# Attention with rotated keys on eight cores: the bias moved between two transposes, rotations and logarithms moved in their queues

## The chip, the cores and the metric

One Trainium2 chip, all eight of its cores, one launch. Each core computes 256 of the 2048 rows of the output. The metric is the device time of the slowest core in microseconds. The cores do not exchange anything; each has its own copy of x and of the weights. They share the chip's power, which shows in the clock granted to TensorE.

## What is computed

One attention layer with rotary positions and a distance bias, then a feed-forward product with the signs of a weight, each followed by a layer norm. The part that matters:

```
qkv = (x @ qkv_w.T).reshape(Bb, Ss, 3, H, D)        # H = 16 heads, D = 64, S = 2048, model 128
q, k = _rope(q, c, s), _rope(k, c, s)
scores = jnp.einsum('bhqd,bhkd->bhqk', q, k) * SCALE
kb = -p * jnp.log1p(a * dist)                       # p, a: one number a head
attn = jax.nn.softmax(scores + kb[None], axis=-1)
out = jnp.einsum('bhqk,bhkd->bhqd', attn, v)
x = _layernorm(x + out @ out_w.T)
x = _layernorm(x + x @ sign(weight).T)
```

All arrays are f32.

## The kernel before

**Tiling.** The 16 heads go in 8 pairs, the 256 rows of a core in two tiles of 128. A pair with one tile of rows is a unit; there are 16 units, numbered u = 0 to 15, and pair u // 2 belongs to unit u. A unit has two steps, i = 2u and 2u + 1, one for each half of the 2048 keys. A step has scores of two heads, h = 0 and 1.

**A step.** TensorE writes the scores of a step into the four banks of sc_ps (`score(i)`, L408, eight matmul records). VectorE adds the bias of each head and keeps a running minimum (`bias(i, h)`, L585, reading the table toe), and after the second step of a unit it forms the maximum of each head (`maximum`, L593). There is one set of score banks: `score(i)` waits until both biases of step i - 1 are done (`pe.wait_ge(biased, 2 * i)`).

**A unit.** ScalarE takes the exponential of each head (L779). VectorE turns each 32 x 32 square of the result (`turn_squares(u, h)`, L607, 2.3 us), and the SyncE queue moves the squares into pM with 16 DMAs (`move(u)`, L284), in two parts of eight, of which each has a semaphore (moved[u % 2][part]). TensorE multiplies by V (`times_v(u)`, L428), ScalarE copies the output (L787), TensorE projects it (`project_out`, L438), and VectorE adds it to y (`residual`, L626).

**What runs beside it.** Projections of later pairs are placed between these steps in the order of the table that `loop_jobs` gives: in unit u up to two V jobs (L379), two K jobs (L375), and a Q job (L372) in odd units. Each job fills one of three general banks, and ScalarE empties it (L717, L743, L740). K jobs end with unit 8. GpSimd applies the rotation to the keys of a pair (L354 to L358), in two halves, and needs for it a copy of the keys with rows exchanged; `rotate(queue, pair)` (L244) issues the four DMAs that make it, from ScalarE's queue or from SyncE's. It waits for the keys (proj_out) and for the rotation of the pair before (k_added). The table of a head's bias is a logarithm over distances (`logarithm(n)`, L766, 2.1 us), in a ring of three tables toe0 to toe2. The table of head n may be written when head n - 3 is done, and `bias` waits for it with `dve.wait_ge(logged, n + 3)`.

**The order in the loop.** Every engine runs its instructions in the order in which they are written here. In its pass u of the loop TensorE does times_v(u), score(2u+6), the jobs, project_out(u), score(2u+7). VectorE does, in its pass u, bias and maximum of step 2u+5, both transposes of unit u+2, the bias of step 2u+6, the reciprocal and residual(u). ScalarE does exponential(u+2, 0), the copy of the output, exponential(u+2, 1), and then, in odd units, logarithm(u+4), the copies of the jobs, logarithm(u+5); in even units the copies and then the rotation of pair (u+6)//2. Ahead of the loop the groups FILL[0] to FILL[4] of jobs are spread between the first steps.

**The opening.** VectorE reduces the angles (L530 to L541), ScalarE takes sines (L749 to L754), VectorE makes cosines of them (L551 to L557), TensorE spreads both over the partitions (jobs TC, TS and TQ, L385 to L390), and ScalarE copies them into the tables. The first pair's projections Q, QR, K and KR (with rows exchanged) run in the same time. FIRST and OPENING (L61 to L63) give the order of these jobs.

Of the kernel before, what the change touches and what calls it, by code (L numbers as in the profile page):

```python
# [18 lines left out]
Q = S // CORES  # L19
# [4 lines left out]
W = S // 4  # L24
# [9 lines left out]
UNITS = NPAIR * QT  # L34
# [23 lines left out]

FIRST = [("Q", 0), ("QR", 0)] + [(kind, 0, c) for c in range(4) for kind in ("K", "KR")]  # L61
TABLES = [("TC", 0), ("TS", 0), ("TC", 1), ("TS", 1), ("TQ",), ("TC", 2), ("TS", 2), ("TC", 3), ("TS", 3)]
OPENING = FIRST[:8] + TABLES + FIRST[8:]  # L63

# [22 lines left out]
def layer(nc, a):  # L87
    with ExitStack() as ctx:
# [9 lines left out]
        xT = sb("xT", [P, S])  # L98
# [145 lines left out]
        def rotate(queue, pair):  # L244
            queue.wait_ge(proj_out, all_keys_out(pair))

            queue.wait_ge(k_added, 2 * (pair - 1))
            for r in range(4):
                src = r ^ 1
                queue.dma_start(rot[32 * r:32 * r + 32],  # L250
                                raw[pair % K_RING][32 * src:32 * src + 32]).then_inc(rot_in[0], 16)
# [3 lines left out]
        @block.sync  # L255
        def _(sp):
            sp.dma_start(freq_c[:], a["freqs"][:, :]).then_inc(angle_in, 16)
            for to, name in ((a_all, "bias_a"), (p_all, "bias_p")):
                sp.dma_start(to[:], bass.AP(tensor=a[name].tensor, offset=a[name].offset, ap=[[0, P], [1, H]])
                             ).then_inc(small_in, 16)  # L260
            for c in range(4):

                sp.dma_start(sel[32 * c:32 * c + 32].rearrange("p (g w) -> p g w", g=4),
                             bass.AP(tensor=a["ident"].tensor, offset=a["ident"].offset,
                                     ap=[[P, 32], [0, 4], [1, 32]])).then_inc(sel_in, 16)
            sp.dma_start(wk[:, P:2 * P], a["wkT"][:, P:2 * P]).then_inc(wk1_in, 16)
            sp.dma_start(wq[:, P:2 * P], a["wqT"][:, P:2 * P]).then_inc(wk1_in, 16)
            sp.dma_start(ident[:], a["ident"][:, :]).then_inc(ident_in, 16)

            def distances(c0, c1):  # L270
                row = a["distances"][0:1, c0:c1]
                return sp.dma_start(dist[:, c0:c1], bass.AP(tensor=row.tensor, offset=row.offset,
                                                            ap=[[1, P], [1, c1 - c0]]))

            def move(u):

                if u >= UNITS - 1:
                    return
                sp.wait_ge(squares, 2 * u + 2)
                if u >= 2:  # L280
                    sp.wait_ge(pv_done, u - 1)
                for r in range(4):
                    for i in range(4):
                        sp.dma_start(pM[32 * r:32 * r + 32, u % 2, :, i].rearrange("p h n q -> p h (n q)"),  # L284
                                     prob_all[32 * i:32 * i + 32, u % 2, :, MV * r:MV * r + MV]
                                     ).then_inc(moved[u % 2][r // 2], 16)

            distances(HALF, TOE).then_inc(near_in, 16)
            for h in range(2):
                sp.dma_start(wv_rows[D * h:D * h + D], a["wv"][:, h::2, :]).then_inc(wv_in, 16)  # L290
            distances(0, HALF).then_inc(far_in, 16)
            sp.dma_start(wk[:, 2 * P:], a["wkT"][:, 2 * P:]).then_inc(wk_in, 16)
            sp.dma_start(wq[:, 2 * P:], a["wqT"][:, 2 * P:]).then_inc(wk_in, 16)
            for h in range(2):
                sp.dma_start(wo[D * h:D * h + D], a["wo"][:, h::2, :]).then_inc(wo_in, 16)
            sp.dma_start(y[:], a["xq"].rearrange("(t p) d -> p t d", p=P)).then_inc(y_in, 16)

            for half in range(2):
                sp.wait_ge(proj_out, keys_out(1, half))
                sp.wait_ge(k_first, 2 * half + 2)  # L300
                for r in range(4):
                    src = r ^ 1
                    sp.dma_start(half_of(rot, half)[32 * r:32 * r + 32],
                                 half_of(raw[1], half)[32 * src:32 * src + 32]).then_inc(rot_in[half], 16)
            move(0)
            move(1)
            for u in range(UNITS):
                move(u + 2)
                if u == 0:
                    rotate(sp, 3)  # L310


            sp.wait_ge(k_added, 2 * (NPAIR - 1))
            sp.wait_ge(k_first, 4)
            sp.dma_start(fw_raw, a["ffnT"][:, :]).then_inc(fw_in, 16)
            for t in range(QT):
                sp.wait_ge(y_done, t + 1)
                sp.dma_start(a["out"][P * t:P * t + P], y_fin[:, t, :]).then_inc(y_out, 16)
            sp.wait_ge(y_out, 16 * QT)
# [41 lines left out]
        def _(pe):  # L361
# [99 lines left out]
                nc.tensor.matmul(sc_ps[:, t, 0:DM], x1T[:, t, :], sgn, start=True, stop=True).then_inc(ffn_done, 1)  # L461

            pe.wait_ge(w_first_in, 16)
            pe.wait_ge(xqT_in, 16)
            for job in OPENING:
                if job[0] == "K":
                    pe.wait_ge(xT_in[job[2]], 16)
                if job == TABLES[0]:

                    pe.wait_ge(proj_out, 4)  # L470
                    for _ in range(3):
                        nc.tensor.matmul(sc_ps[:, 3], w_first[:, 0], xT[:, 0:W], start=True, stop=True)
                    pe.wait_ge(sel_in, 64)
                    pe.wait_ge(sel_done, 2)
                    pe.wait_ge(cosines, 6)
                    pe.wait_ge(sines, 6)
                project(job)
# [41 lines left out]
        def _(dve):  # L519
# [82 lines left out]
            def turn_squares(u, h):  # L602
# [3 lines left out]
                dve.wait_ge(exp_done, 2 * u + h + 1)  # L606
                vec.transpose(prob[u % 2][h], prob[u % 2][h]).then_inc(squares, 1)  # L607

            def invert(u):
                if u >= UNITS:  # L610
                    return
                r = u % RING
                dve.wait_ge(exp_done, 2 * u + 2)
                if u >= RING:
                    dve.wait_ge(y_added, 2 * (u - RING + 1))
                vec.reciprocal(inv_sum[:, r, :], row_sum[:, r, :]).then_inc(inv_done, 1)
# [21 lines left out]
            for u in range(-1, UNITS):  # L638
                for h in range(2):
                    bias_and_maximum(2 * u + 5, h)  # L640
                for h in range(2):
                    turn_squares(u + 2, h)
                for h in range(2):
                    bias_and_maximum(2 * u + 6, h)
                invert(u + 2)
                if 0 <= u < UNITS - 3:
                    residual(u, 0)
                    residual(u, 1)
# [50 lines left out]
        def _(act):  # L699
            sca = nc.scalar  # L700
            act.dma_start(ang, a["positions"][:, :]).then_inc(angle_in, 16)
            act.dma_start(w_first, a["w_first"][:, :, :]).then_inc(w_first_in, 16)
            act.dma_start(xqT[:], a["xqT"][:, :]).then_inc(xqT_in, 16)
            for c in range(4):
                act.dma_start(xT[:, W * c:W * c + W], a["xT"][:, W * c:W * c + W]).then_inc(xT_in[c], 16)

            def empty(job):
                n = number[job]
# [34 lines left out]
                        sca.activation(keys_of(to, job[2]), bank, ACT.Copy).then_inc(proj_out, 1)  # L743

            sca.preload_act_table_set("trig_and_small")
            for job in OPENING[:4]:
                empty(job)
            act.wait_ge(angles, 1)
            sca.activation(half_s, ang, ACT.Sin, scale=0.5).then_inc(sines, 1)  # L749
# [2 lines left out]
                rows = slice(32 * c, 32 * c + 32)  # L752
                sca.activation(tq_rhs[rows, Q + WQ * c:Q + WQ * c + WQ], ang[rows, W:EXT], ACT.Sin).then_inc(sines, 1)
            sca.activation(sin_q, ang, ACT.Sin).then_inc(sines, 1)  # L754
            for job in OPENING[4:]:
                empty(job)
            sca.preload_act_table_set("natural_log_exp_and_others")

# [67 lines left out]
            logarithm(3)  # L826
            for job in FILL[3][4:]:
                empty(job)
            rotate(act, 2)
            for job in FILL[4]:  # L830
                empty(job)
            logarithm(4)
            for job in loop_job[0]:
                empty(job)
            for u in range(UNITS):
                exponential(u + 2, 0)
                copy_output(u)
                if u == UNITS - 1:
                    row_away(0)
                exponential(u + 2, 1)  # L840
                if u % 2:
                    logarithm(u + 4)
                if u:
                    for job in loop_job[u]:
                        empty(job)
                if u % 2:
                    logarithm(u + 5)
                elif u and (u + 6) // 2 < NPAIR:
                    rotate(act, (u + 6) // 2)
                if u == UNITS - 3:  # L850
                    turned_away(0)
                    turned_away(2)
                if u == UNITS - 2:
                    turned_away(4)
                    turned_away(6)
                    sca.preload_act_table_set("sqrt_and_others")
                    deviation(0, 1)
# [57 lines left out]
```

## Time and profile before

| | |
|---|---|
| time, median of 3 runs | 289.87 us (289.52 to 291.32) |
| the profiled execution | 290.45 us |
| its span on the slowest core (core 5) | 288.7 us |
| spans of the eight cores | 282.0 to 288.7 us |
| mean granted clock of TensorE, by core | 0.815 to 0.853 |
| TensorE busy | 254.5 us (88%) |
| VectorE busy | 192.0 us (67%) |
| ScalarE busy | 160.4 us (56%) |
| GpSimd busy | 117.4 us (41%) |

PE stands for TensorE, DVE for VectorE, ACT for ScalarE, POOL for GpSimd, SP for SyncE. SPq and ACTq are the queues' own issuing of DMAs. A clock of 1.00 is TensorE's full clock of 2.4 GHz, 0.50 is 1.2 GHz. In rows of the timeline the number in square brackets is how long the engine was idle ahead of the instruction, and what released it. An f32 matmul leaves two records of the trace.

### The profile page before, as it was taken

The page shows a single profiled execution, that of the slowest core. Times are in us where ns is not written, and L with a number is a line of the kernel's source. Part 1 is how long each engine was busy: PE and PEld are TensorE (multiplying, and loading weights), DVE is VectorE, ACT ScalarE, POOL GpSimd, SP SyncE. Part 2 cuts the span into 40 slices and gives each one's busy share as a digit, 9 for nine tenths or more (in the row PEclk, how much of TensorE's full clock was granted, in tenths as well). Part 3 has the DMA queues.
Part 4 walks back from the last instruction along what each step waited for, and adds up shares of the span by engine and source line. Part 5 has one row for each costly group of instructions (what it writes and reads, how often), then busy time and mean ns, then how long its engine had stood idle before and what let it go on. Part 6 is the DMA issues. An engine that isn't in the chain of part 4 may idle for free.

```text
span 288.7 us, 4720 instructions; the slowest of 8 cores (282.0 to 288.7 us)
## 1 busy us (share of the span) xinstructions
PE 254.5 (88%) x1762; PEld 161.7 (56%) x1762; DVE 192.0 (67%) x297; ACT 160.4 (56%) x205; POOL 117.4 (41%) x56
## 2 busy tenths in 40 slices
PE   0999899969579999959999999999969797969991
PEld 0534346327346666637575757575647474746980
DVE  4928649754757687276858685867685867674255
ACT  1088878938308572476549654964574345343541
POOL 1800049705960398069507940695079300000000
PEclk9998888868868888868888888888877888698996
DMA  4993051899487986978398869785987584838100
GB/s 135 270 238 64 1 125 42 191 236 222 98 195 161 218 175 146 225 161 191 90 222 210 183 141 222 193 209 138 223 207 174 128 193 116 197 74 209 38 3 18
DMA packets 26599, 45.33 MB, mean 157 GB/s; under 512 B 5712, under 2 KB 8912, under 8 KB 25808
## 3 DMA queue, kind: packets, MB, share of 16 engines
q1 hardware_dynamic: 24608, 37.39, 56.1%
q10 hardware_dynamic: 1968, 7.64, 11.0%
q8 instruction: 14, 0.23, 0.3%
q14 instruction: 9, 0.07, 0.1%
HBM read 5.16 MB, written 0.13 MB: 18 GB/s over the span
## 4 chain that ended last, share of the span: by engine, by line
PE 57%; DVE 10%; ACT 8%; issue 7%; POOL 5%; SPq 5%; ACTq 3%; DMA 3%; DVEq 0%; POOLq 0%
PE o_ps L428 18%; PE sc_ps L408 16%; PE g_ps L375 8%; PE g_ps L379 8%; ACT prob_t L779 4%; SPq L284 4%; DVE prob_t L585 4%; ACTq L250 3%; DVE prob_t L607 2%; DMA rot_t<-raw_t 2%; POOL raw_t L358 2%; POOL raw_t L354 2%; POOL rot_t L355 2%; DVE prob_t L537 2%; PE g_ps L438 2%
## 5 line engine op out<-in xcount | busy, mean ns | idle before, releaser
L585 DVE CUSTOM_DVE_ANT_0 prob_t<-sc_ps,toe_t 128x1024 f32<-128x1024 f32 x64 | 76.4, 1212 | 35.6 <-PE sc_ps L408 35.6
L779 ACT ACTIVATE prob_t<-prob_t,neg_max_t,neg_p_t 128x2048 f32<-128x2048 f32 x30 | 62.7, 2090 | 58.3 <-DVE neg_max_t L593 35.5
L408 PE MATMUL sc_ps<-raw_t 64*128 64x512 f32 x256 | 81.0, 760 | 14.0 <-DVE neg_max_h_t L585 13.9
L607 DVE STREAM_TRANSPOSE prob_t<-prob_t 128x2048 f32<-128x2048 f32 x30 | 68.9, 2310 | 30.6 <-ACT prob_t L779 30.6
L354 POOL TENSOR_TENSOR raw_t<-raw_t,rope_t_t 128x1152 f32<-128x1152 f32 x14 | 37.0, 2642 | 101.0 <-DMA rot_t<-raw_t 75.3
L428 PEld LDWEIGHTS o_ps<-pM_t,v_t 128*64 128x64 f32 x1024 | 65.4, 155 | 15.1 <-issue 14.0
L428 PE MATMUL o_ps<-pM_t,v_t 128*64 128x128 f32 x1024 | 69.7, 303 | 0.0
L408 PEld LDWEIGHTS sc_ps<-raw_t 64*128 64x128 f32 x256 | 28.1, 227 | 41.2 <-issue 39.8
L379 PEld LDWEIGHTS g_ps<-wv_t,xM_t 128*128 128x128 f32 x256 | 36.4, 218 | 19.3 <-issue 19.3
L379 PE MATMUL g_ps<-wv_t,xM_t 128*128 128x128 f32 x256 | 39.5, 310 | 0.0
L375 PE MATMUL g_ps<-xT_t,wk_t 128*128 128x512 f32 x56 | 34.5, 721 | 3.8 <-ACT v_t L717 2.9
L358 POOL TENSOR_TENSOR raw_t<-raw_t,rot_t 128x1152 f32<-128x1152 f32 x14 | 36.9, 2632 | 1.1
L355 POOL TENSOR_TENSOR rot_t<-rot_t,rope_t_t 128x1152 f32<-128x1152 f32 x14 | 37.0, 2642 | 0.0
L766 ACT ACTIVATE toe_t<-dist_t,a_all_t 128x2176 f32<-128x2176 f32 (+2 forms) x18 | 34.0, 1901 | 0.0
L743 ACT ACTIVATE raw_t<-g_ps 128x512 f32<-128x512 f32 x31 | 18.4, 596 | 14.2 <-PE g_ps L375 9.8
L717 ACT ACTIVATE v_t<-g_ps 128x512 f32<-128x512 f32 x32 | 18.5, 593 | 11.8 <-PE g_ps L379 11.6
L375 PEld LDWEIGHTS g_ps<-xT_t,wk_t 128*128 128x128 f32 x56 | 10.7, 225 | 10.0 <-issue 5.2
L626 DVE SCALAR_TENSOR_TENSOR y_t<-g_ps,inv_sum_t,y_t 128x128 f32<-128x128 f32 x32 | 11.1, 347 | 7.6 <-PE g_ps L438 6.9
L438 PEld LDWEIGHTS g_ps<-wo_t,o_sb_t 64*128 64x128 f32 x64 | 5.7, 209 | 9.4 <-issue 8.8
L787 ACT ACTIVATE o_sb_t<-o_ps 128x128 f32<-128x128 f32 x16 | 4.3, 271 | 11.8 <-PE o_ps L428 11.8
L438 PE MATMUL g_ps<-wo_t,o_sb_t 64*128 64x128 f32 x64 | 8.6, 348 | 2.0 <-ACT v_t L717 1.1
L593 DVE TENSOR_SCALAR neg_max_t<-neg_max_h_t,p_all_t 128x1 f32<-128x1 f32 x32 | 8.7, 273 | 1.2
(96 smaller groups left out, 131.9 us busy)
## 6 DMA issues: line engine op xcount, KB each, us to landing
pM_t<-prob_t SPq DMA_DIRECT2D x240, 128.0 KB, 2.4
rot_t<-raw_t ACTq DMA_DIRECT2D x20, 288.0 KB, 5.9
rot_t<-raw_t SPq DMA_DIRECT2D x8, 144.0 KB, 2.7
rot_t<-raw_t SPq DMA_DIRECT2D x4, 288.0 KB, 4.5
xT_t<-xT ACTq DMA_DIRECT2D x4, 256.0 KB, 6.6
dist_t<-distances SPq DMA_DIRECT2D x1, 576.0 KB, 10.1
v_t<-wv SPq DMA_DIRECT2D x2, 256.0 KB, 10.4
dist_t<-distances SPq DMA_DIRECT2D x1, 512.0 KB, 12.7
```

The lines of the kernel that those rows point to most:

```text
L354: nc.gpsimd.tensor_tensor(r, r, half_of(cos_t, half), ALU.mult).then_inc(pool_step, 1)
L355: nc.gpsimd.tensor_tensor(t, t, half_of(sin_t, half), ALU.mult).then_inc(pool_step, 1)
L358: nc.gpsimd.tensor_tensor(r, r, t, ALU.add).then_inc(k_added, 1)
L375: mm = nc.tensor.matmul(bank, w, xT[:, W * job[2]:W * job[2] + W], start=True, stop=True)
L379: mm = nc.tensor.matmul(bank[:, P * i:P * i + P], xM[:, P * n:P * n + P], wv[:, P * job[1]:P * job[1] + P], start=True, stop=True)
L408: mm = nc.tensor.matmul(sc_ps[:, 2 * h + c], k[rows, qt, HALF:HK], k[rows, half, W * c:W * c + W], start=True, stop=True)
L428: mm = nc.tensor.matmul(o_ps[D * h:D * h + D, 0:P], v_sb[pair % V_RING][:, n, D * h:D * h + D], pM[:, u % 2, h, :, n, :], start=(n == 0), ...
L438: nc.tensor.matmul(general(("O", u, h))[:, 0:DM], o_sb[u % 2][rows, :], wo[rows, u // 2, :], start=True, stop=True).then_inc(out_done, 1)
L585: vec.tensor_tensor_reduce(prob[u % 2][h][:, HALF * half:HALF * half + HALF], sc_ps[:, 2 * h:2 * h + 2].rearrange("p a b -> p (a b)"), toe ...
L607: vec.transpose(prob[u % 2][h], prob[u % 2][h]).then_inc(squares, 1)
L766: sca.activation(toe[n % TOE_RING][:, c0:c1], dist[:, c0:c1], ACT.Ln, scale=a_all[:, n:n + 1], bias=1.0).then_inc(logged, 1)
L779: sca.activation(to, source, ACT.Exp, bias=neg_max[:, u % 2, h:h + 1], scale=neg_p[:, 2 * (u // 2) + h:2 * (u // 2) + h + 1], accum_out=ro ...
```

## The change

The arithmetic is the same, and so is the set of instructions but for three matmuls. What moves:

1. On VectorE, in passes 1 to 11, the second transpose of unit u+2 stands behind both biases of step 2u+6.
2. On ScalarE, in odd units from 1, logarithm(u+4) stands behind the copies of the unit's jobs, next to logarithm(u+5). logarithm(4) moves from ahead of the loop into unit 0.
3. rotate(act, 2) stands behind the three copies of FILL[4]. rotate(sp, 3) stands in the middle of move(2), behind eight of its 16 DMAs.
4. In the opening K and KR of the first quarter go ahead of Q and QR, and their input xT is loaded ahead of xqT. ScalarE takes the sines behind two copies instead of four. Three matmuls that only kept TensorE busy ahead of the tables are gone.

```diff
-FIRST = [("Q", 0), ("QR", 0)] + [(kind, 0, c) for c in range(4) for kind in ("K", "KR")]
+FIRST = [("K", 0, 0), ("KR", 0, 0), ("Q", 0), ("QR", 0)] + [(kind, 0, c) for c in (1, 2, 3) for kind in ("K", "KR")]
...
                 for r in range(4):
+                    if u == 2 and r == 2:
+
+                        rotate(sp, 3)
                     for i in range(4):
...
             for u in range(UNITS):
                 move(u + 2)
-                if u == 0:
-                    rotate(sp, 3)
...
                 if job == TABLES[0]:
-
-                    pe.wait_ge(proj_out, 4)
-                    for _ in range(3):
-                        nc.tensor.matmul(sc_ps[:, 3], w_first[:, 0], xT[:, 0:W], start=True, stop=True)
                     pe.wait_ge(sel_in, 64)
...
+            def between(u):
+
+                return 0 < u < UNITS - 4
+
...
-                for h in range(2):
-                    turn_squares(u + 2, h)
+                turn_squares(u + 2, 0)
+                if not between(u):
+                    turn_squares(u + 2, 1)
                 for h in range(2):
                     bias_and_maximum(2 * u + 6, h)
+                if between(u):
+                    turn_squares(u + 2, 1)
...
-            act.dma_start(xqT[:], a["xqT"][:, :]).then_inc(xqT_in, 16)
             for c in range(4):
                 act.dma_start(xT[:, W * c:W * c + W], a["xT"][:, W * c:W * c + W]).then_inc(xT_in[c], 16)
+                if c == 0:
+                    act.dma_start(xqT[:], a["xqT"][:, :]).then_inc(xqT_in, 16)
...
-            for job in OPENING[:4]:
+            for job in OPENING[:2]:
                 empty(job)
...
             for job in FILL[3][4:]:
                 empty(job)
-            rotate(act, 2)
             for job in FILL[4]:
                 empty(job)
-            logarithm(4)
+            rotate(act, 2)
...
-                if u % 2:
-                    logarithm(u + 4)
-                if u:
+                if u == 0:
+                    logarithm(4)
+                else:
                     for job in loop_job[u]:
                         empty(job)
                 if u % 2:
+                    logarithm(u + 4)
                     logarithm(u + 5)
```

**ScalarE, unit 1.** From the copy of the output of unit 1 to its last logarithm, before. L779 is the exponential, L766 the logarithm of a head into one of the tables toe, L717 a copy of a V job, L743 of a K job, L740 of the Q job.

```order
L787 ACTIVATE o_sb1_t<-o_ps 128x128
L779 ACTIVATE prob_t,row_sum_t<-prob_t,neg_max_t,neg_p_t 128x2048
L766 ACTIVATE toe2_t<-dist_t,a_all_t 128x2176
L717 ACTIVATE v1_t<-g_ps1 128x512
L743 ACTIVATE raw1_t<-g_ps2 128x512
L717 ACTIVATE v1_t<-g_ps0 128x512
L743 ACTIVATE raw1_t<-g_ps1 128x512
L740 ACTIVATE raw1_t<-g_ps2,q_scale_t 128x2x128
L766 ACTIVATE toe0_t<-dist_t,a_all_t 128x2176
```

The same stretch of the changed kernel, whose line numbers are six higher:

```order
L793 ACTIVATE o_sb1_t<-o_ps 128x128
L785 ACTIVATE prob_t,row_sum_t<-prob_t,neg_max_t,neg_p_t 128x2048
L723 ACTIVATE v1_t<-g_ps1 128x512
L749 ACTIVATE raw1_t<-g_ps2 128x512
L723 ACTIVATE v1_t<-g_ps0 128x512
L749 ACTIVATE raw1_t<-g_ps1 128x512
L746 ACTIVATE raw1_t<-g_ps2,q_scale_t 128x2x128
L772 ACTIVATE toe2_t<-dist_t,a_all_t 128x2176
L772 ACTIVATE toe0_t<-dist_t,a_all_t 128x2176
```

The logarithm into toe2, that of head 5, has moved from ahead of the five copies to behind them. Units 3, 5 and 7 have the same form.

**VectorE, its pass 1.** From the maxima of step 7 to the reciprocal, before. L607 is the transpose, L585 the bias (two rows each), and the toe in it is the table that it reads.

```order
L593 TENSOR_SCALAR neg_max_t<-neg_max_h_t,p_all_t 128x1
L607 STREAM_TRANSPOSE prob_t<-prob_t 128x2048 x2
L585 ISA prob_t,neg_max_h_t<-sc_ps,toe1_t 128x1024
L585 ISA neg_max_h_t 128x1
L585 ISA prob_t,neg_max_h_t<-sc_ps,toe2_t 128x1024
L585 ISA neg_max_h_t 128x1
L616 RECIPROCAL inv_sum_t<-row_sum_t 128x2
```

The same in the changed kernel:

```order
L591 TENSOR_SCALAR neg_max_t<-neg_max_h_t,p_all_t 128x1
L605 STREAM_TRANSPOSE prob_t<-prob_t 128x2048
L583 ISA prob_t,neg_max_h_t<-sc_ps,toe1_t 128x1024
L583 ISA neg_max_h_t 128x1
L583 ISA prob_t,neg_max_h_t<-sc_ps,toe2_t 128x1024
L583 ISA neg_max_h_t 128x1
L605 STREAM_TRANSPOSE prob_t<-prob_t 128x2048
L618 RECIPROCAL inv_sum_t<-row_sum_t 128x2
```

The second transpose has moved behind both biases. The second bias reads toe2, the table whose logarithm moved on ScalarE.

**ScalarE, the opening.** From the loads to the last sine, before. L743 and L740 are copies of the first jobs, L749 to L754 the sines.

```order
L703 DMA xqT_t<-xqT 128x256
L705 DMA xT_t<-xT 128x512 x4
L745 ACT_TABLE_LOAD
L740 ACTIVATE raw_t<-sc_ps,q_scale_t 128x2x128
L740 ACTIVATE rot_t<-sc_ps,q_scale_t 128x2x128
L743 ACTIVATE raw_t<-sc_ps 128x512
L743 ACTIVATE rot_t<-sc_ps 128x512
L749 ACTIVATE prob_t<-prob_t 128x576
L753 ACTIVATE prob_t<-prob_t 32x64 x4
L754 ACTIVATE prob_t<-prob_t 128x576
```

And in the changed kernel:

```order
L709 DMA xT_t<-xT 128x512
L711 DMA xqT_t<-xqT 128x256
L709 DMA xT_t<-xT 128x512 x3
L751 ACT_TABLE_LOAD
L749 ACTIVATE raw_t<-sc_ps 128x512
L749 ACTIVATE rot_t<-sc_ps 128x512
L755 ACTIVATE prob_t<-prob_t 128x576
L759 ACTIVATE prob_t<-prob_t 32x64 x4
L760 ACTIVATE prob_t<-prob_t 128x576
L746 ACTIVATE raw_t<-sc_ps,q_scale_t 128x2x128
L746 ACTIVATE rot_t<-sc_ps,q_scale_t 128x2x128
```

The two copies that need q_scale now stand behind the sines, and the first quarter of xT is loaded ahead of xqT.

## Rows read from the trace of the kernel before

**Rows 1.** Windows, core 5: busy us and count per engine, clock, DMA share, GB/s.

```profile
84.50:99.20 14.70, 14.45 (x107) 9.62 (x106) 10.59 (x15) 11.10 (x12) 0.70 (x1) 0.80 0.83 190
...
113.10:131.80 18.70, 15.76 (x110) 9.96 (x108) 10.51 (x15) 10.95 (x12) 7.97 (x4) 0.76 0.85 187
...
145.70:160.30 14.60, 14.35 (x110) 9.49 (x108) 10.51 (x15) 10.99 (x12) 6.65 (x3) 0.81 0.91 211
160.30:174.40 14.10, 14.03 (x107) 9.12 (x106) 10.59 (x15) 7.04 (x9) 9.07 (x4) 0.81 0.73 167
...
218.40:232.30 13.90, 11.90 (x104) 8.37 (x102) 10.48 (x15) 5.73 (x7) 8.08 (x4) 0.81 0.67 158
```

**Rows 2.** Timeline of unit 5: start us, length us, engine, line, operation.

```profile
152.76 2.10 ACT L766 ACTIVATE toe_t<-dist_t,a_all_t 128x2176 f32<-128x2176 f32 x1
...
156.24 1.22 DVE L585 CUSTOM_DVE_ANT_0 prob_t<-sc_ps,toe_t 128x1024 f32<-128x1024 f32 x1
...
157.45 0.47 ACT L740 ACTIVATE raw_t<-g_ps,q_scale_t 128x256 f32<-128x256 f32 x1
...
157.83 2.10 ACT L766 ACTIVATE toe_t<-dist_t,a_all_t 128x2176 f32<-128x2176 f32 x1
158.02 2.31 PE L408 MATMUL sc_ps<-raw_t 64*128 64x512 f32 x8
```

**Rows 3.** The page's DMA issues, then one issue from the chain of waits.

```profile
pM_t<-prob_t SPq DMA_DIRECT2D x240, 128.0 KB, 2.4
...
79.29 0.59 SPq L284
```

**Rows 4.** Scores after a wait: two rows of the timeline, one window.

```profile
61.58 3.50 PE L408 MATMUL sc_ps<-raw_t 64*128 64x512 f32 x8 [1.41 <-DVE neg_max_h_t L585]
...
229.96 2.39 PE L408 MATMUL sc_ps<-raw_t 64*128 64x512 f32 x8 [2.00 <-DVE neg_max_h_t L585]
...
80.00:84.00 4.00, 2.95 (x8) 1.16 (x8) 1.58 (x5) 0.00 (x0) 3.92 (x2) 0.62 0.90 209
```

**Rows 5.** Timeline: the rotations of pairs 2 and 3 and the stall in unit 3.

```profile
81.52 2.61 POOL L358 TENSOR_TENSOR raw_t<-raw_t,rot_t 128x1152 f32<-128x1152 f32 x1
...
86.16 2.10 ACT L779 ACTIVATE prob_t<-prob_t,neg_max_t,neg_p_t 128x2048 f32<-128x2048 f32 x1 [9.87 <-DVE neg_max_t L593]
...
90.83 3.45 SPq L250 DMA_DIRECT2D rot_t<-raw_t  x4
...
111.71 2.62 POOL L358 TENSOR_TENSOR raw_t<-raw_t,rot_t 128x1152 f32<-128x1152 f32 x1
...
119.28 2.10 ACT L779 ACTIVATE prob_t<-prob_t,neg_max_t,neg_p_t 128x2048 f32<-128x2048 f32 x1 [8.19 <-issue]
...
126.24 2.07 PE L375 MATMUL g_ps<-xT_t,wk_t 128*128 128x512 f32 x2 [2.94 <-ACT v_t L717]
```

**Rows 6.** Timeline of units 9 and 10: V jobs and scores.

```profile
209.54 2.42 PE L379 MATMUL g_ps<-wv_t,xM_t 128*128 128x128 f32 x16
...
214.81 3.64 PE L408 MATMUL sc_ps<-raw_t 64*128 64x512 f32 x8 [1.57 <-DVE neg_max_h_t L585]
...
222.74 2.39 PE L408 MATMUL sc_ps<-raw_t 64*128 64x512 f32 x8
```

**Rows 7.** Timeline of the opening.

```profile
12.83 0.75 DVE L541 TENSOR_SCALAR prob_t<-prob_t 128x576 f32<-128x576 f32 x1
...
16.41 0.70 ACT L749 ACTIVATE prob_t<-prob_t 128x576 f32<-128x576 f32 x1
...
16.60 2.84 PE L472 MATMUL sc_ps<-xT_t,raw_t 128*128 128x512 f32 x6
...
17.15 0.76 DVE L551 TENSOR_TENSOR prob_t<-prob_t 128x576 f32<-128x576 f32 x1 [2.52 <-ACT prob_t L749]
...
19.48 1.20 PE L390 MATMUL sc_ps<-prob_t,sel_t 32*128 32x512 f32 x4
```

**Rows 8.** Timeline of core 3, a score at full clock.

```profile
198.74 1.99 PE L408 MATMUL sc_ps<-raw_t 64*128 64x512 f32 x8 [1.21 <-DVE neg_max_h_t L585]
```

More of the change, by code:

```diff
@@ L463, in _ @@
             pe.wait_ge(w_first_in, 16)
-            pe.wait_ge(xqT_in, 16)
             for job in OPENING:
+                if job == ("Q", 0):
+                    pe.wait_ge(xqT_in, 16)
                 if job[0] == "K":
@@ L754, in _ @@
             sca.activation(sin_q, ang, ACT.Sin).then_inc(sines, 1)
-            for job in OPENING[4:]:
+            for job in OPENING[2:]:
                 empty(job)
```

## The prediction

> **What bounds the kernel now.** I read the windows by unit first, then the chain of work that ended last, the timeline of one unit, and the waits. A unit u is one step of the loop of 16, counted from the start of its times_v. The windows [rows 1] show TensorE (PE) busy for 14.35 of 14.60 us in unit 5 and 14.03 of 14.10 in unit 6, at a granted clock of 0.81: units 1 to 8 are bound by PE, and no wait of VectorE (DVE), ScalarE (ACT) or the queues ends last there. Two kinds of place differ. In unit 3 (18.70 us) PE is short 2.94 us. In units 9 to 12 the key projections are gone and PE waits for the bias: unit 10 has 11.90 busy of 13.90. Ahead of the loop a serial stretch of angles, sines and tables holds PE back until 19.48 us.
>
> So an edit can gain in the opening, in unit 3 and in units 9 to 12, and anything that makes PE wait in units 1 to 8 costs its full length.
>
> **Logarithms behind the copies, the largest term.** In odd units pair (u+3)/2 starts, and its second head needs the table of logarithm(u+4): bias(2u+6, 1) waits for logged of n+3, n = u+4, and score(2u+7) waits for both biases of step 2u+6. Before, this logarithm ran right behind the second exponential. In unit 5 it ran from 152.76 to 154.86, and the bias that reads it began at 156.24, behind two transposes: the wait cost nothing. In the changed order the same logarithm stands behind five copies, so in the place that logarithm(u+5) has now: the copy of Q starts at 157.45, and the next logarithm runs from 157.83 to 159.93 [rows 2]. PE produces those five banks at its own pace, so the copies can't come earlier: V, K, V, K, Q end on PE at 157.4 whatever ACT does. The bias then runs from 160.0 to 161.2, and score(2u+7), which began at 158.02, begins at about 161.3: **+3.3 us**. It happens in units 1, 3, 5 and 7, together **+13.2**.
>
> What queues behind it on DVE: the second transpose of unit u+2 (2.3 us), the reciprocal and the residual. The transpose ends 17.8 us into the unit instead of 9.5. Move u+2 needs 16 issues 0.6 us apart and 2.4 us to land [rows 3], some 12.4 us, so it is complete 30 us after the start of unit u, and times_v(u+2) comes at 18 + 14 = 32: still covered, by under 2 us.
>
> **PE restarts slowly after such a wait.** Eight score records take 2.39 us in the loop. After a wait of 1.41 us they took 3.50, and at 80 to 84 us, after the longest wait of the loop, the clock was 0.62 [rows 4], that is part at 1.2 GHz. One wait of 2.00 us cost nothing (2.39). A wait of 3.3 us lies among those that cost, so I take +1.2 us in each of the four units, **+4.8**, with 0 and 5.3 as ends.
>
> **Rotations of pairs 2 and 3.** Before, rotate(3) stood on SP behind all 16 copies of move(2): issued from 90.83, and POOL finished pair 3 at 114.33. ACT had come to rotate(4) at about 111.1, waited for k_added and then issued, which is the 8.19 us ahead of the exponential at 119.28; an undisturbed rotation costs it 4.8. The excess of 3.3 us reached PE as 2.94 us of idleness and a slow restart [rows 5]. That is unit 3 at 18.70 instead of 14.60: **-4.1**. Now rotate(3) is issued after eight copies. It must still wait for pair 2, whose last addition ended at 84.13. Moving rotate(2) behind three copies makes pair 2 about 1.5 us later, so relative to the present times SP issues rotate(3) at about 86 instead of 90.83, and pair 3 ends near 109.5, ahead of 111.1. The second half of move(2) is about 3.5 us later and lands near 97, ahead of times_v(2) at 99.2 [rows 1]. If pair 3 were late again, up to 3.3 us of that stall would come on top, but only in unit 3. logarithm(4) (2.1 us) moves into the 9.87 us in which ACT waits for the next maximum, and costs nothing; without that gap it would delay the exponential by its own length.
>
> **Bias between the squares.** In units 1 to 11 both biases of step 2u+6 now run ahead of the second transpose. Units 2, 4, 6 and 8 are bound by PE and give nothing. In unit 10 the score ends at 225.13, the two biases would end at 227.6, PE has finished project_out at 227.96, since it then waits 2.00 us, and score(27) begins there and not at 229.96 [rows 4, 6]: **-2.0**. Units 9 and 11 carry a logarithm: in unit 9 the last V job ends on PE at 211.96, copy, logarithm and bias take 0.6 + 2.1 + 1.3, and the score starts at 216.0 and not at 214.81; unit 11 has the same form. **+2.4** for the two. Unit 12 keeps its order.
>
> **The opening.** The angles are ready at 13.58. The half sine ran at 16.41, behind four copies that waited for q_scale; now it runs at once, and only two copies, which need no q_scale, stand ahead of it. DVE's wait of 2.52 us ahead of its square falls away [rows 7], so the cosines, which release the table matmul at 19.48, are ready near 16.9. PE must have finished its eight projections too: they ended where the three extra matmuls began, 16.60, and the first one now waits for xT, some 0.5 us longer. The first table matmul starts near 17.0 instead of 19.48: **-2.4**, between -1.2 (xT late) and -2.8. From there to unit 0 the chain shifts as a whole; the distances have landed long before. The three matmuls removed kept PE busy for 2.84 us in a gap that no longer exists, so they cost nothing. The Trainium skill, TensorE: Matmul & The Clock Gate, Part 1, says that the array is throttled by default and activity releases it, which speaks against taking warm-up matmuls out: by it the tables would run at half clock, if a gap is left; without a gap the sum stands as it is.
>
> **Sum.** -2.4 + 13.2 + 4.8 - 4.1 - 2.0 + 2.4 = +11.9. The profiled execution spans 288.7 us and took 290.45, against a median of 289.87, so it is an ordinary one. 289.87 + 11.9 = 301.8, taken as **302 us**.
>
> **Rivals.**
> - *The forecast, slow restarts in most of the four units:* 302 us, chance 0.58; own range 299.5 to 304.5.
> - *The waits, but PE keeps its clock:* 302 - 4.8 = 297 us. For it: the wait of 2.00 us. Against: the other two. Chance 0.20.
> - *The moves become late.* In odd units the second transpose is 8.3 us later, and in even units the transfer of the rotation falls on the first half of the move. If part 0 of a move lands after 24.6 us, the bias of the next even unit is late; it decides from about 2 us of lateness. Price about 1 to 2 us in each of three pairs: 306 us. For it: the cover is under 2 us. Chance 0.12.
> - *The clock rises (the other side).* On core 3 the granted clock was 1.00 for a time, where the eight score records take 1.99 us and not 2.39 [rows 8]. There the bias is what holds PE back (a wait of 1.21 us), which the new order takes away. If PE's waits brought that clock about, an even unit would shrink by about 2.1 us and an odd one by 1.9, 15 us over units 1 to 8: 287 us. It needs six of the eight units to come out under 290. Against: units 9 to 12 have such waits already and unit 10 still shows 0.81. The Trainium skill, same page and part, describes a current limiter at 13/16 once three cores of a die run dense matmuls, held while the load lasts; by it looser work could free the clock, and the rows at 0.81 agree with its level. Chance 0.06, the rest of it partial (294 to 298).
> - *The late logarithm is hidden, so nothing much changes:* it would need the last copy done by about 8 us into the unit, and it ends at 12.2. Then -2.4 - 4.1 - 2.0 = 281 us. Chance 0.04.
>
> **Numbers.** The range takes in the three slower cases, the clock kept and a part of the clock raised: 295 to 306.5. About 1% is what a measurement of this kernel can tell from none. Slower by over 1%: 0.90, the three slower cases, since even the lowest of them is 7 us above the present time. Faster: 0.07, the hidden logarithm and half of the raised clock; within 1%: 0.03, where the clock rises over part of the loop and gives back what the waits take.
>
> **What would show it.** Right: on ACT in units 1, 3, 5, 7 two logarithms side by side behind the copies; on DVE a bias that waits about 6 us for ACT's logarithm; PE waiting over 3 us ahead of every second score, then records of over 3 us; odd units of 18 to 19 us, even ones of 14; unit 3 without its own stall; the first table matmul at 17.0. Wrong: odd units of 14.6, or a clock of 1.00 through units 2 to 8.

## The result, and the profile after

The changed kernel takes 306.28 us (median of 4 runs, 305.31 to 309.57) against 290.04 us beside it: a ratio of 1.055, 95% interval 1.046 to 1.064. It is slower, as forecast (302 us, range 295 to 306.5), by 16 us and not by 12. The ratios leave out executions in which the two dies ran at different clocks and took different times; the medians do not. The profiled execution spans 303.5 us, 14.8 more than before.

The windows by unit, core 5, to be read against [rows 1]; columns as there:

```profile
79.30:97.90 18.60, 15.23 (x109) 9.62 (x108) 10.57 (x15) 11.32 (x12) 8.96 (x5) 0.78 0.55 123
...
112.30:131.60 19.30, 15.94 (x108) 9.89 (x108) 10.57 (x15) 11.21 (x12) 11.70 (x5) 0.74 0.70 162
...
146.20:165.50 19.30, 15.93 (x108) 9.88 (x108) 10.56 (x15) 11.21 (x12) 11.26 (x5) 0.74 0.69 162
165.50:180.10 14.60, 14.60 (x107) 9.82 (x106) 10.58 (x15) 7.04 (x9) 4.38 (x2) 0.76 0.68 158
...
231.00:242.30 11.30, 11.30 (x104) 8.12 (x102) 10.09 (x14) 5.73 (x7) 6.70 (x3) 0.87 0.76 178
...
274.10:283.40 9.30, 9.30 (x104) 8.74 (x102) 4.19 (x9) 6.59 (x9) 0.00 (x0) 0.81 0.58 135
283.40:290.50 7.10, 7.10 (x88) 6.55 (x86) 1.99 (x5) 1.79 (x4) 0.00 (x0) 0.81 0.00 0
```

Unit 5 went from 14.60 to 19.30 us. Unit 6, whose work is the same, went from 14.10 to 14.60, all of it PE busy: it begins before the clock is back. Unit 10 fell from 13.90 to 11.30. The last two rows are units 13 and 14, which read as follows before:

```profile
262.70:270.50 7.80, 7.80 (x104) 7.34 (x103) 4.14 (x9) 6.17 (x9) 0.00 (x0) 1.00 0.64 150
270.50:276.50 6.00, 6.00 (x88) 5.54 (x88) 2.03 (x5) 1.91 (x5) 0.00 (x0) 1.00 0.00 0
```

Same work on this core, clock 1.00 before and 0.81 after. Not every core of the kernel before was so fast here: by the starts of their copies of the output, its cores 0 and 1 took 9.0 and 9.3 us for unit 13 and 7.1 for unit 14. The timeline of unit 5 after, to [rows 2]:

```profile
156.26 1.22 DVE L583 CUSTOM_DVE_ANT_0 prob_t<-sc_ps,toe_t 128x1024 f32<-128x1024 f32 x1 [3.08 <-DMA pM_t<-prob_t]
...
157.87 0.47 ACT L746 ACTIVATE raw_t<-g_ps,q_scale_t 128x256 f32<-128x256 f32 x1
...
158.24 4.10 ACT L772 ACTIVATE toe_t<-dist_t,a_all_t 128x2176 f32<-128x2176 f32 x2
...
160.37 1.23 DVE L583 CUSTOM_DVE_ANT_0 prob_t<-sc_ps,toe_t 128x1024 f32<-128x1024 f32 x1 [2.87 <-ACT toe_t L772]
...
161.75 3.78 PE L409 MATMUL sc_ps<-raw_t 64*128 64x512 f32 x8 [3.11 <-DVE neg_max_h_t L583]
...
165.46 5.31 PE L429 MATMUL o_ps<-pM_t,v_t 128*64 128x128 f32 x64
```

The clock of the same core while the score and the first part of the output product ran:

```profile
161.70:165.40 3.70, 3.65 (x8) 1.27 (x8) 2.77 (x4) 0.64 (x1) 3.70 (x3) 0.50 0.08 19
165.50:167.50 2.00, 2.00 (x21) 2.00 (x22) 1.80 (x4) 0.26 (x1) 1.92 (x2) 0.50 0.89 208
```

Read the timeline from below. The score waited 3.11 us for the bias, the bias waited for the logarithm, and the logarithm began when the copy of Q was done. The score then took 3.78 us instead of 2.39, and even the output product behind it took 5.31 instead of the 4.43 that it takes in the loop of the kernel before, as the clock was 0.50 until 167.5. The first row of the timeline is one that the sum did not have: the first bias waited 3.08 us for the first half of a move. Here the logarithm covers it.

The opening after, to [rows 7]:

```profile
8.16 3.75 PE L376 MATMUL sc_ps<-xT_t,raw_t 128*128 128x512 f32 x4 [8.16 <-DMA xT_t<-xT]
...
13.55 0.68 ACT L755 ACTIVATE prob_t<-prob_t 128x576 f32<-128x576 f32 x1 [1.00 <-DVE prob_t L539]
...
16.38 1.02 PE L376 MATMUL o_ps<-xT_t,raw_t 128*128 128x512 f32 x2
...
17.75 1.13 PE L391 MATMUL sc_ps<-prob_t,sel_t 32*128 32x512 f32 x4 [0.35 <-ACT rot_t L749]
...
24.86 1.99 PE L409 MATMUL sc_ps<-raw_t 64*128 64x512 f32 x8
```

The tables start at 17.75 and not at 19.48, a gap of 0.35 us without the three extra matmuls. The first score before, for comparison:

```profile
27.59 2.39 PE L408 MATMUL sc_ps<-raw_t 64*128 64x512 f32 x8
```

It started 2.73 us later than in the changed kernel and took 2.39 us instead of 1.99: core 5 had a clock of 0.81 there before and 1.00 after.

### The profile page after: what moved, and what is told of

Same layout as the page of the kernel before. It is cut to its first block, busy times and chain, and to the rows that moved or that the text cites. A ratio compares the mean times of both kernels' runs of the same rounds, so it can differ in the third digit from the quotient of the medians.

```text
span 303.5 us, 4708 instructions; the slowest of 8 cores (297.3 to 303.5 us)
## 1 busy us (share of the span) xinstructions
PE 256.1 (84%) x1756; PEld 164.9 (54%) x1756; DVE 192.4 (63%) x297; ACT 162.3 (53%) x205; POOL 116.2 (38%) x56
## 4 chain that ended last, share of the span: by engine, by line
PE 66%; DVE 10%; ACT 10%; issue 6%; DMA 3%; POOL 3%; ACTq 1%; DVEq 0%; POOLq 0%
PE o_ps L429 23%; PE sc_ps L409 22%; PE g_ps L380 9%; PE g_ps L376 7%; ACT toe_t L772 4%; DVE prob_t L583 4%; ACT prob_t L785 3%; DMA rot_t<-raw_t 2%; DVE prob_t L605 2%; DVE prob_t L535 2%; PE sc_ps L452 1%; DMA freq_c_t<-freqs 1%; PE g_ps L439 1%; POOL raw_t L359 1%; POOL raw_t L355 1%
## 5 line engine op out<-in xcount | busy, mean ns | idle before, releaser
L583 DVE CUSTOM_DVE_ANT_0 prob_t<-sc_ps,toe_t 128x1024 f32<-128x1024 f32 x64 | 77.3, 1219 | 62.7 <-PE sc_ps L409 31.3
L409 PE MATMUL sc_ps<-raw_t 64*128 64x512 f32 x256 | 84.4, 789 | 28.3 <-DVE neg_max_h_t L583 25.2
L429 PEld LDWEIGHTS o_ps<-pM_t,v_t 128*64 128x64 f32 x1024 | 69.7, 163 | 17.4 <-issue 16.3
L429 PE MATMUL o_ps<-pM_t,v_t 128*64 128x128 f32 x1024 | 74.0, 315 | 0.0
L409 PEld LDWEIGHTS sc_ps<-raw_t 64*128 64x128 f32 x256 | 29.0, 234 | 56.1 <-issue 51.9
L376 PE MATMUL g_ps<-xT_t,wk_t 128*128 128x512 f32 x56 | 31.5, 661 | 1.5 <-ACT wv_t L726 1.5
L749 ACT ACTIVATE raw_t<-g_ps 128x512 f32<-128x512 f32 x31 | 18.2, 598 | 9.0 <-PE g_ps L376 9.0
L376 PEld LDWEIGHTS g_ps<-xT_t,wk_t 128*128 128x128 f32 x56 | 9.8, 209 | 6.7 <-issue 2.7
L793 ACT ACTIVATE o_sb_t<-o_ps 128x128 f32<-128x128 f32 x16 | 4.3, 271 | 16.4 <-PE o_ps L429 16.4
L376 PE MATMUL sc_ps<-xT_t,raw_t 128*128 128x512 f32 x4 | 3.8, 1094 | 8.2 <-DMA xT_t<-xT 8.2
## 6 DMA issues: line engine op xcount, KB each, us to landing
dist_t<-distances SPq DMA_DIRECT2D x1, 576.0 KB, 12.1
```

The lines of the kernel that those rows point to most:

```text
L376: mm = nc.tensor.matmul(bank, w, xT[:, W * job[2]:W * job[2] + W], start=True, stop=True)
L409: mm = nc.tensor.matmul(sc_ps[:, 2 * h + c], k[rows, qt, HALF:HK], k[rows, half, W * c:W * c + W], start=True, stop=True)
L429: mm = nc.tensor.matmul(o_ps[D * h:D * h + D, 0:P], v_sb[pair % V_RING][:, n, D * h:D * h + D], pM[:, u % 2, h, :, n, :], start=(n == 0), ...
L583: vec.tensor_tensor_reduce(prob[u % 2][h][:, HALF * half:HALF * half + HALF], sc_ps[:, 2 * h:2 * h + 2].rearrange("p a b -> p (a b)"), toe ...
```

## Experiments

"Before beside it" is the kernel before, run on the same chip together with the experiment. By unit, times are the intervals between the starts of two copies of the output (L787 before), the interval of unit u from copy u to copy u + 1. The core is named each time.

**1. The logarithm put back in the changed kernel.**

```diff
                 if u == 0:
                     logarithm(4)
                 else:
+                    if u % 2:
+                        logarithm(u + 4)
                     for job in loop_job[u]:
                         empty(job)
                 if u % 2:
-                    logarithm(u + 4)
                     logarithm(u + 5)
```

> The changed kernel with one edit undone: logarithm(u+4) stands ahead of the copies again in odd units. Theory (the late logarithm costs the wait and the slow restart in units 1, 3, 5, 7 and some of it in 9 and 11): the odd units fall from about 19.3 us to under 15.5, PE no longer waits over 3 us ahead of the second score, and what is left are the gains of the other parts, so 278 to 284 us. Rival (the moves are what is late, since the bias waited 3.1 us for a transfer in unit 5, and the logarithm only hides it): odd units stay at 17 us or more and the time is 293 to 300 us.

Measured: 285.74 us, ratio 0.987 (0.981 to 0.993). The loss is gone, so it is the logarithm. But the gain is smaller than expected (278 to 284), and unit 5 on core 0 shows a part of the reason:

```profile
146.45 1.23 DVE L583 CUSTOM_DVE_ANT_0 prob_t<-sc_ps,toe_t 128x1024 f32<-128x1024 f32 x1 [3.22 <-DMA pM_t<-prob_t]
...
148.98 2.39 PE L409 MATMUL sc_ps<-raw_t 64*128 64x512 f32 x8 [0.52 <-DVE neg_max_h_t L583]
```

With the logarithm early, the late move is what is left: the bias waits 3.22 us for it, and 0.52 us of that reach PE. In unit 7 PE waited 0.62 us in the same way, and in unit 9 it waited 2.50 us for the bias, against 1.57 in the kernel before. Another part stands in the tail: on core 2, the slowest of this profile, times_v(14) waited 3.66 us for the last move (experiment 7 has such a row). The rival was right about the mechanism and wrong about its size.

**2. The logarithm alone, in the kernel before.**

```diff
-                if u % 2:
-                    logarithm(u + 4)
                 if u:
                     for job in loop_job[u]:
                         empty(job)
                 if u % 2:
+                    logarithm(u + 4)
                     logarithm(u + 5)
```

> The kernel before with the logarithm of odd units behind the copies, and nothing else. Theory: all of the loss is here. Four waits of 3.3 us (unit 3 has its own stall of 4.1 as well, of which the wait may hide part) and four restarts that cost about 2 us each, so units 1, 5 and 7 take about 19.4 us each instead of 14.6, and the time is 305 to 312 us. Rival (the loss needs the bias between the squares, which delays the moves): 292 to 298 us.

Measured: 311.03 us, ratio 1.071 (1.056 to 1.085). Both transposes run in their old order here, so the bias between them is not needed for the loss. Unit 5 on core 0:

```profile
159.73 4.10 ACT L766 ACTIVATE toe_t<-dist_t,a_all_t 128x2176 f32<-128x2176 f32 x2
161.86 1.22 DVE L585 CUSTOM_DVE_ANT_0 prob_t<-sc_ps,toe_t 128x1024 f32<-128x1024 f32 x1 [3.71 <-ACT toe_t L766]
...
163.24 3.78 PE L408 MATMUL sc_ps<-raw_t 64*128 64x512 f32 x8 [3.10 <-DVE neg_max_h_t L585]
```

The same wait of 3.1 us and the same 3.78 us behind it.

**3. Extra matmuls in the wait of the changed kernel.** They write a bank that ScalarE has emptied; nothing reads them.

```diff
                 project_out(u)
+                if u in (1, 3, 5, 7):
+                    q = ("Q", (u + 7) // 2)
+                    pe.wait_ge(proj_out, number[q] + 1)
+                    for _ in range(3):
+                        nc.tensor.matmul(general(q)[:], wk[:, P:2 * P], xT[:, 0:W], start=True, stop=True)
                 score(2 * u + 7)
```

> The changed kernel with three extra matmuls of 128x512 in units 1, 3, 5 and 7 while PE waits for the bias; their result is not read. Theory (of the 5.3 us that an odd and an even unit lost together, 3.3 is the wait and 2.0 the slow restart): the score after the wait takes 2.3 to 2.5 us and not 3.8, the output product after it 4.4 and not 5.2, the wait itself stays, and the time falls by 6 to 9 us to 297 to 300. Rival (the low clock comes from the power that the die draws, not from PE's idleness): the records stay long and the time stays within 2 us of 306.

Measured: 298.31 us (297.23 to 304.06, 6 runs). That is 3.2% above the kernel before beside it (289.18); the changed kernel, which did not run beside it, was 5.5% above its own. Unit 5 on core 0:

```profile
154.40 3.44 PE L512 MATMUL g_ps<-xT_t,wk_t 128*128 128x512 f32 x6
157.77 2.39 PE L409 MATMUL sc_ps<-raw_t 64*128 64x512 f32 x8
160.09 4.43 PE L429 MATMUL o_ps<-pM_t,v_t 128*64 128x128 f32 x64
```

The wait is about as long as before, now filled; score and product are back at 2.39 and 4.43. So the slow restart costs (3.78 - 2.39) + (5.31 - 4.43) = 2.3 us in unit 5. It is idleness that brings the half clock, not the power of the matmuls: with more work in the same place units 1 to 8 took 127.4 us on core 0, against 133.7 there in the changed kernel and 135.1 on its core 5. Cores 4 to 7 of this profile had a mean clock of 0.92 to 0.94 (core 0: 0.83), so part of the difference in the medians may be theirs.

**4. The bias between the transposes, alone.** The part of the diff on `between`, in the kernel before.

> The kernel before with both biases of step 2u+6 ahead of the second transpose in passes 1 to 11, and nothing else. Theory: units 2 to 8 stay at PE's own time, units 9 to 11 lose their waits for the bias of 1.6 to 2.0 us, so 284 to 288 us. Rival (the move starts two us later in every unit and times_v or the bias waits for it): no gain or up to 4 us slower, 289 to 294 us.

Measured: 288.36 us, ratio 0.999 (0.993 to 1.004): no difference that can be told. Theory and rival both hold, in different units. On core 0, units 10 and 11 took 12.0 and 13.2 us (15.1 and 15.0 in the profile before), but units 5 and 7 took 15.3 and 15.8 (14.3 and 14.5), with this ahead of the score in unit 5:

```profile
152.01 1.22 DVE L585 CUSTOM_DVE_ANT_0 prob_t<-sc_ps,toe_t 128x1024 f32<-128x1024 f32 x1 [3.55 <-DMA pM_t<-prob_t]
```

Unit 13 took 12.0 us on this core (9.0 before), since times_v(14) waited 2.77 us for the last move.

**5. The rotations and logarithm(4), alone.** Their part of the diff, in the kernel before.

> The kernel before with rotate(2), rotate(3) and logarithm(4) at their new places, and nothing else. Theory: pair 3 is ready before ScalarE comes to rotate(4), unit 3 falls from 18.7 to about 14.6 us and everything else stays: 284 to 287 us. Rival (the stall moves to another unit, since the second half of move(2) and pair 2 are later): the loss turns up in units 1 or 2 and the time is 288 to 291 us.

Measured: 288.03 us, ratio 0.993 (0.988 to 0.998). On core 5 the interval that holds the stall fell from 17.7 to 13.9 us. Its timeline, to [rows 5]:

```profile
86.13 3.44 SPq L250 DMA_DIRECT2D rot_t<-raw_t  x4
...
108.81 2.63 POOL L358 TENSOR_TENSOR raw_t<-raw_t,rot_t 128x1152 f32<-128x1152 f32 x1
...
111.90 4.11 ACTq L250 DMA_DIRECT2D rot_t<-raw_t  x4
```

Pair 3 is done at 111.44, under 0.5 us before ScalarE asks. On core 5 units 1 and 2 stayed without a wait, but the rival shows on other cores. On core 4, the slowest of this profile, unit 1 took 17.7 us instead of 14.6, since the second half of move(2) now comes late for times_v(2), which then also runs 1.3 us longer:

```profile
100.70 5.75 PE L428 MATMUL o_ps<-pM_t,v_t 128*64 128x128 f32 x64 [1.77 <-DMA pM_t<-prob_t]
```

Three more cores waited 0.2 to 1.3 us in that place, none in the kernel before. The median moved by 2.0 us and not by 4.1. Two things go with that: this new wait, and that the interval with the stall had been 14.6 to 18.0 us on the eight cores before, so not all had the whole stall.

**6. The opening, alone.**

> The kernel before with the new opening, and nothing else. Theory: the first score starts about 2.7 us earlier and that is kept to the end: 286 to 288 us. Rival (the change before unit 0 of 4.6 us in the changed kernel was mostly clock, which was 1.00 there for longer): the first score is 2.7 us earlier, and the end moves by 1 us or less or by over 4, as the clock falls.

Measured: 286.82 us, ratio 0.993 (0.988 to 0.998). The first score starts at 24.94 on core 5 (27.59 before), and the gain holds to the end. Of these 2.65 us the new order gives 1.7, as the tables start at 17.80 and not at 19.48. The other 1.0 us is clock: from there to the first score it took 7.14 us at 1.00, and 8.11 before at 0.81 (7.14 also on core 0 of the kernel before, which had 1.00). In the nine profiles with the new opening no core stood at 0.81 between 20 and 52 us, in the four with the old one 8 of 32 did; whether the opening brings that is not shown.

**7. Bias between the transposes in passes 10 and 11 only**, with experiment 1's edit: `return u in (10, 11)`.

> The changed kernel with logarithm(u+4) back ahead of the copies and the bias between the transposes in passes 10 and 11 alone. Theory (in odd units with K jobs the late second transpose makes the first half of the next move late, which cost about 0.5 to 1.3 us in units 5 and 7 and about 0.9 in unit 9): two to three us under the version with the logarithm put back and all passes changed, so 281 to 284 us. Rival (those passes cost nothing): 285 to 287 us, the same as that version.

Measured: 282.30 us, ratio 0.976 (0.968 to 0.983). This beats both kernels, and by about 1% the version of experiment 1, each taken against the kernel before beside it; the two intervals touch. Units 5, 7 and 9 are back at 14.3, 14.4 and 15.1 on core 0, and unit 10 keeps its 11.6. Not all of that reaches the end, since times_v(14) now waits for the last move, here on core 5:

```profile
258.07 6.46 PE L429 MATMUL o_ps<-pM_t,v_t 128*64 128x128 f32 x64 [3.76 <-DMA pM_t<-prob_t]
```

All eight cores have this wait, of 0.36 to 3.76 us; in the kernel before four had it, of 1.29 at most.

**8. Pass 12 as well.**

> The version with logarithm(u+4) back ahead of the copies and the bias between the transposes in passes 10 and 11, with pass 12 as well. Theory: unit 12 waits for the bias as units 10 and 11 did (16.0 us in the kernel before, with PE busy for 13.2), so it falls by about 2 us and the time to 280 to 281 us. Rival (the last transpose is then late for the last move and the tail waits for it, or the clock takes it back): 282 to 284 us.

Measured: 281.31 us, with the kernel before at 281.53 on this chip, which granted higher clocks to both; no gain over the version without pass 12 can be read from it. The profile (core 2) has the wait for the last move too:

```profile
259.98 6.14 PE L429 MATMUL o_ps<-pM_t,v_t 128*64 128x128 f32 x64 [3.73 <-DMA pM_t<-prob_t]
```

Since experiment 7 has the same row without pass 12, it is not the cost of pass 12 alone.

**9. The tail's clock.** First the changed kernel again, then with passes 1 to 9 only (`return 0 < u < 10`), twice.

> The changed kernel once more, for a second profile. Theory: units 1, 3, 5 and 7 at 19 to 20 us, score records after the wait at 3.8 us, 303 to 308 us in all. Whether the last three units again run at a clock of 0.81 on all cores is open: if the change causes it, they take 9.1 us or more and 7.1 us again; if it is chance, some cores show 7.8 and 6.0 as in the kernel before.

> The changed kernel, with the bias between the transposes in passes 1 to 9 alone, so that units 10 and 11 have their old order. Theory A (the short unit 10 keeps the load of the die up, and so the clock at 0.81 in the last three units, which gives the gain back): unit 10 takes 14 us and not 11.4, but units 14 and 15 take 7.8 and 6.0 us and not 9.3 and 7.1, so the time moves by under 2 us from 305. Theory B (the tail's clock has nothing to do with unit 10): the last units stay at 9.3 and 7.1 on all cores and the time rises by about 3 us to 308 or more.

> The changed kernel with the bias between the transposes in passes 1 to 9 alone, once more, since the chip of the first time granted a clock of 1.00 nearly throughout, also to the kernel before. Theory A (the short unit 10 keeps the clock at 0.81 in the last units): on a chip that grants 0.81 in the loop the last two intervals are 7.8 and 6.0 us, unit 10 takes about 14 and not 11.4, and the time is 303 to 307 us. Theory B (the tail's clock has nothing to do with unit 10): 9.3 and 7.1 us on all cores, and 306 to 310 us.

The repeat took 305.14 us, with units 13 and 14 at 8.8 to 9.4 and 7.1 us on the eight cores (9.1 to 10.4 and 7.1 the first time). With the opening alone they had 7.8 to 8.1 and 6.0. The version without passes 10 and 11 fell twice on chips with a higher clock (292.59 against 281.53, and 292.05 against 282.30); its tail took 7.8 and 6.0, but most of its loop had a clock near 1.00 too. So it does not decide between the theories. Experiment 7 narrows them: its unit 10 took 11.6 to 11.7 us on all eight cores and its unit 14 took 6.0, so a short unit 10 is not enough for the slow tail. What brings the tail's 0.81 stays open. The two runs do show that the loss is there at a higher clock: on core 0 units 1, 3, 5 and 7 took 16.1 to 17.3 us beside even ones of 12.1 to 12.5.

## Why the prediction was right, and where it missed

- **The logarithm behind the copies: right.** +3.3 us a unit was the term; on core 5 PE waited 3.10 or 3.11 us in each of the four, and experiments 1 and 2 show it by itself, from both sides. The sign "a bias that waits about 6 us" is there in unit 1 (6.14); in unit 5 the late move took the first half of that wait. The four parts measured alone multiply to 1.071 x 0.999 x 0.993 x 0.993 = 1.055, the ratio of the whole. Each factor has an interval of half a per cent or more to either side, so that the third digit agrees is chance.
- **The restart: mechanism right, size wrong.** The sum had "+1.2 us in each of the four units", with 5.3 for all four as the upper end; on core 5 it is 2.3 us in unit 5 and 8.1 in all four (scores of 3.05, 3.78, 3.78 and 3.78, products of 5.05, 5.21, 5.31 and 5.37), outside those ends. The term was read from the score alone, where the low clock ended inside it; after this wait it lasted into the product as well. Units 1 to 8 took 134.9 us on core 5 (79.3 to 214.2) against 118.4 before (84.5 to 202.9): +16.5, where the sum had 13.2 + 4.8 - 4.1 = 13.9. With the four waits as measured (12.4) and the restarts (8.1) it is 12.4 + 8.1 - 4.1 = 16.4.
- **Rotations: right for unit 3, too hopeful for move(2).** Unit 3 lost its stall, and experiment 5 shows it alone, at half the size in the median. The forecast had the second half of move(2) "ahead of times_v(2)" by 2 us; in experiment 5 it came late on four cores, by up to 1.77 us. In the changed kernel no core shows that wait.
- **Bias between the squares: right for units 9 to 11** (unit 10: -2.6 against -2.0; units 9 and 11: +1.3 and +1.0, together +2.3 against +2.4), **wrong for the odd units before them.** "Still covered, by under 2 us" was worked out for times_v and not for the first bias of the unit behind, which needs only half of a move but much earlier. In unit 5 that half landed 10.1 us into the unit, and the bias had waited 3.08 us for it. The forecast named it as a rival, with its cost in the even units; it is in the odd ones, hidden here by the logarithm and visible in experiments 1 and 4. (16 issues 0.6 us apart and 2.4 us to land are 12.0 us, not 12.4; nothing hangs on it.) What the shorter units 10 and 11 save was also taken to reach the end. In experiments 1, 4 and 7 the last move is then late for times_v(14), which no term had.
- **The opening: right, and helped.** -2.4 was the term, for the first table matmul, with -1.2 and -2.8 as ends; it came 1.7 us earlier, at 17.75 and not at 17.0. The first score came 2.7 us earlier, and the 1.0 us between is the higher clock, which no term had. Unit 0 came 4.65 us earlier (64.81 against 69.46), as core 5 kept a clock of 1.00 until 54 us, where it had had 0.81 from about 20. The removed matmuls cost nothing: the first table matmul behind the gap took 1.13 us, and 1.20 before.
- **Not in the sum: the tail.** From unit 13 on the changed kernel is 3.4 us longer (29.4 against 26.0), at the lower clock shown above. Its cause is open (experiment 9).

On core 5: -5.2 up to the start of unit 1, +16.5 in units 1 to 8, +0.1 in units 9 to 12, +3.4 in the tail, together +14.8. The sum had -2.4, +13.9, +0.4 and nothing, together +11.9. So three terms were off by about 3 us each, and one of them the other way.

That the median lies in the range is partly luck. It is 0.2 us below the upper end, outside the 299.5 to 304.5 of the rival that was forecast. The upper end came from late moves at 306 us, and these are not what made the kernel slower than 302: the restarts and the tail are.

## What to carry to other kernels

When a producer moves behind work of a bottleneck engine on an in-order queue, it is timed by that engine from then on: look up every consumer of it and where the bottleneck waits for them. Price a wait of TensorE as the wait and the half-clock work behind it, over all instructions until the clock is back; filling it with throw-away matmuls brought the loss from 5.5% to 3.2%. An order that helps where one engine has slack can hurt where it has none: take it for the passes that show the wait, and check the first consumer of half a transfer, not just the last. Look at all cores: here the waits for late moves stand on some of them only, and the slowest core sets the time.

## What was not expected of the hardware

- In unit 5, after 3.1 us without work, TensorE took 2.3 us longer over the next 72 records, at 1.2 GHz (clock 0.50) until 167.5 us; with filler matmuls the same records ran at the old pace. The Trainium skill, TensorE: Matmul & The Clock Gate, Part 1, says that activity releases the throttle; these two measurements agree.
- The granted clock is a matter of the core and the chip. Two windows of the kernel before, the first of core 0, the second of core 3, which share a die, each from its own start:

```profile
184.00:192.00 8.00, 8.00 (x83) 6.23 (x82) 6.34 (x8) 4.54 (x5) 7.92 (x4) 0.81 0.86 198
...
184.00:192.00 8.00, 7.65 (x84) 5.30 (x84) 5.63 (x14) 5.96 (x9) 7.92 (x4) 1.00 0.86 204
```

  One has 0.81, the other 1.00, at the same work. The Trainium skill, same page and part, describes the current limiter as taking a whole die to 13/16; these windows differ from that, and the measurement decides. On two other chips the kernel before took 281.5 and 282.3 us instead of 290.
